# Four stacked attention layers: scores made once and turned by TensorE, or made twice and never turned

## The edit

The program is rewritten around another softmax. Units become groups: one group is four heads and all 256 queries of a slot. For a group,

- `row` makes the scores with the queries in the rows, 8 products a group, for the maximum alone. In s, x and 2 each head's product is 32 rows deep (its part of the stacked operands), in 3 it is 64 rows deep;
- VectorE reduces each to a column of maxima, and `split` writes the maxima as a high and a low part; TensorE turns the two blocks of maxima, and VectorE copies them to `shifts`;
- `turned_scores` makes the scores again with 128 keys in the rows and 256 queries in the columns, two heads (j) and two blocks of keys (c) at a time in two banks. The bank begins with the maximum, spread over all rows by a product with ones (or with `sel`); in s and 3 with the distance or the mask in bf16 through an identity before it;
- ScalarE takes the exponential of both banks in one instruction of 1,024 columns (in s two of 512), and its output is the operand of the value products: there is no transpose of the exponentials and no copy of them;
- the sums come out of the value products through columns of ones in the values (s, x, 2), from a product with ones (0), or from sums that GpSimd makes of four blocks and a product with ones (3). The reciprocal is exp(-ln(sum)) on ScalarE.

Value biases go through the output projections once (`fold`), so the transfer of the broadcast bias rows is gone. The stacked keys of x and 2 are made by one projection each, split by GpSimd, and spread over the rows by transfers through DRAM. The cutting of heads is gone. Glue steps are placed one tick or more after the step that each needs; a slot's rows start after its queries are ready.

```diff
-            def turn(u):
-                pe.wait_ge(exp_ready, u.n + 1)
...
-                for c in range(u.slot.chunks):
-                    mm = pe.transpose(ps_t[:, u.n % 2, c * P:(c + 1) * P], probs[:, u.n % 3, c * P:(c + 1) * P],
-                                      w("ident"))
-                mm.then_inc(probs_turned, 1)
...
+            def row(r):
+                g, s = r.group, r.group.slot
+                to = ps_r[:, r.n % R_BANKS, :]
+                if r.n >= R_BANKS:
+                    pe.wait_ge(row_free, r.n - R_BANKS + 1)
+                if r.shift:
+                    pe.wait_ge(split_done, 2 * g.n + 2)
+                    for qt in range(2):
+                        mm = pe.transpose(to[:, qt * P:(qt + 1) * P], maxima[:, qt, :], w("ident"))
+                    mm.then_inc(row_full, 1)
+                    return
...
+                    rows = slice(r.head * 32, (r.head + 1) * 32)
+                    pe.matmul(to[:, 0:s.keys], queries[s.b][rows, g.g, q], k_stack[s.layer][rows, g.g, k],
+                              start=True, stop=True, tile_position=(r.head * 32, 0)).then_inc(row_full, 1)
+
+            def turned_scores(item):
...
+                if s.layer in "3s":
+                    src = mask_turned[:, s.b * 4 + 2 * cc:s.b * 4 + 2 * cc + 2, :] if s.layer == "3" else dist_b[:, :, :]
+                    for j in range(2):
+                        pe.matmul(banks[j], ident_b[:, :], src, start=True, stop=False)
+                for j in range(2):
...
+                    pe.matmul(banks[j], lhs, shifts[rows, g.n % 2, :].unsqueeze(1).to_broadcast([rows.stop - rows.start, 2, SQ]),
+                              start=s.layer in "0x2", stop=False, tile_position=(rows.start, 0))
+                for c in range(2):
+                    for j in range(2):
...
+                            mm = pe.matmul(to, k_stack[s.layer][rows, g.g, key:key + P], queries[s.b][rows, g.g, :],
+                                           start=False, stop=(c == 1), tile_position=(at, 0))
+                mm.then_inc(turn_full, 1)
...
+            def value_products(v):
...
+                elif s.layer == "3":
+                    for c in range(4):
+                        p = probs[:, v.items[c // 2].e % RING, :, :, :]
+                        for j in range(2):
+                            at = v.pair * P + j * HW
+                            pe.matmul(o[j * HW:(j + 1) * HW, 0:SQ], vals3[:, s.b * 4 + c, at:at + HW], p[:, j, c % 2, :],
+                                      start=(c == 0), stop=(c == 3), tile_position=(0, j * HW))
+                    pe.wait_ge(presummed, 3 * (v.i + 1))
...
+            def turned(item):                                   # ScalarE
+                act.wait_ge(turn_full, item.m + 1)
...
+                        ins = act.activation(to, flat, ACT.Exp, scale=-1.0 if g.slot.layer == "3" else 1.0)
...
-            sp.dma_start(bv_sb, bv_rows.partition_broadcast(P)).then_inc(loaded, 16)
...
+        _parts = {"0": [(0, 0)], "s": [(0, 0), (1, 0)], "3": [(0, 0), (0, 1), (1, 0), (1, 1)]}.get(
+            _s.layer, [(0, 0), (1, 0), (0, 1), (1, 1)])
+        _t = _shift + 2
...
+        if (_s.layer, _s.b, _g) in QREADY:
+            _cur = max(_cur, QREADY[_s.layer, _s.b, _g].tick + 1)
```

More of the change, by code:

```diff
@@ L121 @@
[L121 to L149, removed]
@@ L171, in q_stacks @@
[L171 to L193, removed]
@@ L196 @@
[L196 to L227, removed]
-        else:
[L229 to L242, removed]
@@ L245, in ctx_norm @@
[L245 to L259, removed]
@@ L262, in keys3_steps @@
-def keys3_steps(chunks):
-    return [step for c in chunks for half in range(B)
-            for step in (("PE", "keys3", c, half), ("ACT", "keys3_bias", c, half))]
-def values3_steps():
-    return [step for half in range(2) for c in range(NC // P)
-            for step in (("PE", "values3", c, half), ("DVE", "values3_bias", c, half))]
-def load(t):
-    pv = tick(t - PV_LAG)
-    products = {"centre": 1, "variance": 1, "fc": 8}
-    glue = sum(products.get(step[1], 4) for _, step, _ in GLUE_AT[t] if step[0] == "PE")
-    return glue + (1 if pv and pv.n in GROUP_OF_END else 0)
@@ L313, with __init__ @@
-LAST_X = max(u.n for u in UNITS if u.slot.layer == "x")
-def program(nc, first_w, rest_w, early_w, cols, bv_rows, bv3_row, x_t, ctx_t, dist, mask, out):
+        self.groups = []
+class Group:
+    def __init__(self, slot, g, n):
+        self.slot, self.g, self.n = slot, g, n
+        self.t_items = []
+class Row:
+    def __init__(self, group, hp, qt, j, shift=False):
+        self.group, self.hp, self.qt, self.j, self.shift = group, hp, qt, j, shift
+        self.head = 2 * hp + j
+class Turned:
+    def __init__(self, kind, *args):
+        self.kind, self.args = kind, args
@@ new lines, with __init__, at @@
+class Values:
+    def __init__(self, group, part, items):
+        self.group, self.part, self.items = group, part, items
+class Step:
+    def __init__(self, eng, name, *args, after=(), pv=None, turned=None, b=0):
+        self.eng, self.name, self.args, self.b = eng, name, args, b
+        self.after, self.pv, self.turned = list(after), pv, turned
+ROW_AT, TURN_AT, PV_AT, STEPS = {}, {}, {}, []
+def at(step, tick):
+    step.tick = max([tick] + [s.tick + (0 if s.eng == step.eng == "PE" else 1) for s in step.after])
+    STEPS.append(step)
+    return step
@@ new lines, with chain, norm @@
+SLOTS = [Slot(layer, b) for layer in "0sx23" for b in range(B)]
+SLOT = {(s.layer, s.b): s for s in SLOTS}
+GROUPS, ready = [], {("0", 0): 1, ("0", 1): 1}
+last_glue, last_o, last_pair = [], [], []
+QREADY, OFREE = {}, {}
+def chain(b, tick, first, steps):
+    out = list(first)
+    for s in steps:
+        s.b = b
+        s.after += out
+        out = [at(s, tick)]
+    return out
+def norm(b, tick, first, g, e, dst):
+    return chain(b, tick, first, [
+        Step("PE", "centre"), Step("ACT", "square"), Step("PE", "variance"), Step("ACT", "log"),
+        Step("ACT", "rstd"), Step("DVE", "scale", g, dst), Step("DVE", "shift", e, dst)])
@@ new lines, in q_stacks @@
+def q_stacks(b, tick, first, w, src, bias, layer):
+    before, splits = list(first), []
+    lo = list(first)
+    for r in range(2):
+        pe = at(Step("PE", "q_stacks", w, src, r, after=before, b=b), tick)
+        scale = at(Step("DVE", "q_scale", bias, r, after=[pe], b=b), tick)
+        low = at(Step("ACT", "q_lo", r, after=[scale], b=b), tick)
+        split = at(Step("DVE", "q_split", r, after=[low], b=b), tick)
+        before = [scale]
+        splits.append(split)
+        for g in (2 * r, 2 * r + 1):
+            QREADY[layer, b, g] = split
+    return [splits[1]]
@@ new lines @@
+VSREADY, FC0 = {}, {}
+_cur = 1
+for _s in SLOTS:
+    _cur = max(_cur, ready[_s.layer, _s.b])
+    _last_o = None
+    for _g in range(1 if _s.layer == "0" else SG):
+        _group = Group(_s, _g, len(GROUPS))
+        GROUPS.append(_group)
+        _s.groups.append(_group)
+        if (_s.layer, _s.b, _g) in QREADY:
+            _cur = max(_cur, QREADY[_s.layer, _s.b, _g].tick + 1)
+        _units = [(0, qt, 0) for qt in range(2)] if _s.layer == "0" else [
+            (hp, qt, j) for hp in range(2) for qt in range(2) for j in range(2)]
+        for _hp, _qt, _j in _units:
+            while _cur in ROW_AT:
+                _cur += 1
+            ROW_AT[_cur] = Row(_group, _hp, _qt, _j)
+            _cur += 1
+        _shift = _cur + 1
+        while _shift in ROW_AT:
+            _shift += 1
+        ROW_AT[_shift] = Row(_group, 0, 0, 0, shift=True)
+        _group.shift = ROW_AT[_shift]
+        _parts = {"0": [(0, 0)], "s": [(0, 0), (1, 0)], "3": [(0, 0), (0, 1), (1, 0), (1, 1)]}.get(
+            _s.layer, [(0, 0), (1, 0), (0, 1), (1, 1)])
+        _t = _shift + 2
+        for _hp, _cc in _parts:
+            while _t in TURN_AT:
+                _t += 1
+            _item = Turned("scores", _group, _hp, _cc)
+            _item.tick = _t
+            TURN_AT[_t] = _item
+            _group.t_items.append(_item)
+            _t += 2
+        _ti = _group.t_items
+        if _s.layer == "0":
+            _vs = [Values(_group, 0, _ti)]
+        elif _s.layer == "s":
+            _vs = [Values(_group, 0, _ti)]
+        elif _s.layer == "3":
+            _vs = [Values(_group, 0, _ti[0:2]), Values(_group, 1, _ti[2:4])]
+        else:
+            _vs = [Values(_group, 0, _ti[0:2]), Values(_group, 1, _ti[2:4])]
+        for _v in _vs:
+            _t = _v.items[-1].tick + (3 if _s.layer == "3" else 2)
+            while _t in PV_AT:
+                _t += 1
+            _v.tick = _t
+            PV_AT[_t] = _v
+            for _item in _v.items:
+                _item.pv = _v
+            if _s.layer == "3":
+                _v.pair = 2 * _g + _v.part
+                _v.o_free = list(last_o)
+                _e = epilogue(_s.b, _t + 1, _v, "3", list(last_o), _v.pair)
+                last_o[:] = [_e]
+                if _v.pair == PAIRS - 2:
```

(103 more changed lines are left out.)

1174 lines of the change are left out of this document (599 added, 575 removed).

## What the kernel has to compute

```python
# L0: one head of width 128, no scaling
x = softmax(qp @ kp.T) @ vp + x
# L1: 16 heads of width 8; self-attention with a bias by distance, then cross-attention, then a gated MLP
scores = q @ k.T / sqrt(8) - slope[h] * abs(i - j)
x = layernorm(x + merge(softmax(scores) @ v) @ Wo.T + bo)          # 256 keys
x = layernorm(x + merge(softmax(q @ kx.T / sqrt(8)) @ vx) @ Wc.T)  # 512 keys
x = layernorm(x + (silu(a) * b_) @ w3.T + b3)
# L2: 16 heads of width 8 on layernorm(x) and layernorm(ctx), then an MLP
# L3: 16 heads of width 64, 512 keys, a boolean mask, then a projection, residual and layernorm
```

## Where the time went without the edit

| what | value |
|---|---|
| median of 3 runs | 491.32 us |
| profiled execution, its time | 489.04 us |
| its span in the trace | 486.9 us |
| PE (TensorE) busy | 441.7 us, 91% |
| DVE (VectorE) busy | 343.4 us, 71% |
| ACT (ScalarE) busy | 308.9 us, 63% |
| POOL (GpSimd) busy | 77.9 us, 16% |
| chain that ended last | PE 68%, DVE 11%, issue 9%, ACT 8% |
| mean granted TensorE clock | 0.992 of full speed |

### One profiled run, no edit

How to read it: one execution, slowest core, us unless ns; L and a number is a source line. 1 busy time by engine, 2 the same in 40 slices (tenths; PEclk the granted TensorE clock), 3 DMA queues, 4 the chain that set the end, 5 groups by cost and what they waited for, 6 DMA issues and landing times.

```text
span 486.9 us, 10644 instructions
## 1 busy us (share of the span) xinstructions
PE 441.7 (91%) x3650; PEld 302.1 (62%) x3650; DVE 343.4 (71%) x962; ACT 308.9 (63%) x839; POOL 77.9 (16%) x86
## 2 busy tenths in 40 slices
PE   1869899998999898998999989999899999999995
PEld 0446566764776576666766666676566666656663
DVE  0265877778988976579665898888766677567671
ACT  1223777758786868687777766775557645556651
POOL 0105500003700270101801009110001100000000
PEclk9997999999999999999999999999999999999999
DMA  8900000000000000000000000000000000000000
GB/s 280 380 1 2 1 2 2 1 2 1 1 2 1 3 2 1 1 1 2 1 2 1 1 1 2 1 2 2 1 1 1 2 2 0 1 1 3 1 12 11
DMA packets 2292, 8.97 MB, mean 18 GB/s; under 512 B 320, under 2 KB 1472, under 8 KB 1984
## 3 DMA queue, kind: packets, MB, share of 16 engines
q1 hardware_dynamic: 2240, 8.30, 4.6%
HBM read 8.04 MB, written 0.26 MB: 17 GB/s over the span
## 4 chain that ended last, share of the span: by engine, by line
PE 68%; DVE 11%; issue 9%; ACT 8%; DMA 1%; POOL 1%; SPq 0%; DVEq 0%; ACTq 0%
PE ps_t L507 16%; PE ps_o L527 13%; PE ps_s L499 9%; PE ps_s L488 7%; DVE neg_max L650 4%; PE ps_o L534 3%; ACT probs L815 3%; PE ps_g L560 2%; PE ps_p L603 2%; ACT probs_t L824 2%; PE ps_p L613 2%; PE ps_g L564 2%; PE ps_g L572 1%; PE ps_g L553 1%; PE ps_g L580 1%
## 5 line engine op out<-in xcount | busy, mean ns | idle before, releaser
L507 PEld LDWEIGHTS ps_t<-w_sb,probs 128*128 128x128 f32 x912 | 107.8, 141 | 62.2 <-ACT probs L815 28.5
L507 PE MATMUL ps_t<-w_sb,probs 128*128 128x128 f32 x912 | 140.6, 276 | 4.5 <-ACT probs_t L824 2.8
L815 ACT ACTIVATE probs<-biased,neg_max 128x256 f32<-128x256 f32 (+1 forms) x128 | 78.6, 614 | 79.6 <-DVE neg_max L662 79.2
L815 ACT ACTIVATE probs<-ps_s,neg_max 128x512 f32<-128x512 f32 x132 | 90.9, 689 | 59.6 <-DVE neg_max L650 58.2
L650 DVE TENSOR_REDUCE neg_max<-ps_s 128x1 f32<-128x512 f32 x132 | 89.1, 684 | 34.5 <-PE ps_s L499 34.3
L670 DVE COPY probs_t<-ps_t 128x512 f32<-128x512 f32 (+1 forms) x130 | 80.3, 618 | 0.6 <-issue 0.4
L917 POOL TENSOR_SCALAR q_split_heads<-q_all,col_sb 128x256 fp32r<-128x256 f32 x56 | 51.0, 932 | 148.1 <-DVE q_split_heads L741 148.1
L527 PE MATMUL ps_o<-probs_t,vals 128*8 128x128 f32 (+2 forms) x1312 | 67.2, 276 | 2.4 <-DVE attn_high L690 0.8
L824 ACT COPY probs_t<-ps_t 128x512 f32<-128x512 f32 (+1 forms) x130 | 67.3, 518 | 2.8 <-PE ps_t L507 2.8
L662 DVE CUSTOM_DVE_ANT_0 biased<-ps_s,neg_mask 128x512 f32<-128x512 f32 x64 | 43.8, 686 | 31.1 <-PE ps_s L488 31.1
L527 PEld LDWEIGHTS ps_o<-probs_t,vals 128*8 128x8 f32 (+2 forms) x1312 | 50.6, 111 | 15.8 <-issue 14.6
(11 more groups left out here) (118 smaller groups left out, 556.0 us busy)
## 6 DMA issues: line engine op xcount, KB each, us to landing
w_sb<-rest_w SPq DMA_DIRECT2D x1, 4096.0 KB, 18.0
vals<-early_w SPq DMA_DIRECT2D x1, 1344.0 KB, 8.8
ctx_sb<-ctx_t SPq DMA_DIRECT2D x1, 512.0 KB, 4.4
bv_sb<-bv_row SPq DMA_DIRECT2D x1, 512.0 KB, 18.5
w_sb<-first_w SPq DMA_DIRECT2D x1, 384.0 KB, 3.1
x<-x_t SPq DMA_DIRECT2D x1, 256.0 KB, 3.3
vals<-dist SPq DMA_DIRECT2D x1, 256.0 KB, 9.8
attn<-mask SPq DMA_DIRECT2D x1, 256.0 KB, 10.1
```

The source lines that it names most:

```text
L507: mm = pe.transpose(ps_t[:, u.n % 2, c * P:(c + 1) * P], probs[:, u.n % 3, c * P:(c + 1) * P], w("ident"))
L815: act.activation(probs[:, u.n % 3, 0:s.keys], src, ACT.Exp, bias=neg_max[:, u.n % 8:u.n % 8 + 1], scale=-1.0 if s.bias else 1.0, accum_out ...
```

## Expected

The prediction took TensorE, busy 91% of the span, to bound the kernel's middle. Its terms: 491 - 22 - 8 + 20 - 10 - 9 + 20 = 482 us, less 12 for fills: 470 us, range 436 to 506.

## Measured

Slower: a run takes 20.1% more time than it did.

The kernel after took 589.64 us (median of four runs, 587.77 to 593.94) beside 491.92 us for the kernel before on the same chip: 1.201 times as long, with a 95% interval of 1.193 to 1.209. So it is 98 us slower. Further down, three kernels with shallow products were run twice each, and their two executions differ by 2.5 to 3.7%, the longer one with the lower mean clock.

The account below looks back on a forecast made before the run.

Parts of the forecast that it names:

- TensorE bounds the kernel, so the sum goes by TensorE: Middle of the kernel: TensorE is busy 91% of the span, with VectorE and ScalarE staying under its 8 to 9 us a group.
- Each product costs what its columns cost in the kernel before: All matmuls: priced by columns, about 0.43 us for 512, with four such instructions over two row tiles at 1.13 us.
- The groups of the cross-attention and the third layer (x and 2) get cheaper, 22 us in all: 16 groups of x and 2: four turned items, 3.4 us, replace 32 transposes, 4.3 us; 1 to 2 us less each.
- The self-attention (s) gets 8 us cheaper: Self-attention s: the rows are narrower, -8 us.
- The last attention costs 20 us more: Eight groups of 3: mask, shift and float32 scores, about 1.7 us an item against 1.09 for transposes, plus sums; +20 us.
- Twelve fewer stacked key projections give 10 us: Stacked key projections: twelve fewer of them, -10 us.
- The wait of 9.3 us for the bias rows goes: Wait for the bias rows: the 9.3 us wait disappears, -9 us.
- Seams between the stages cost 20 us: Seams: the MLP's chain outlasts the other batch entry's 36 rows, and the first glue is longer; +20 us.
- Fewer, longer products have fewer fills, 12 us: TensorE: fewer, longer products have fewer fills, taken as another 12 us less.
- The strongest way to the other side: 32-row products don't overlap: 32-row products: no overlap like 64-row ones adds 30 to 50 us, about 510 us; slower overall had chance 0.26.

## Review

### Why the prediction was wrong

**The main cause.** The forecast was 470 us, faster; the time was 589.6 us. The main cause is TensorE's clock. The new score products are shallow, 32 rows for the scores and 2 rows for the maximum that is spread over a bank, and with them the granted clock fell from 0.992 to 0.825 of 2.4 GHz, with long stretches at the half level. With all of them 64 rows deep, and no wait, column or order changed, the kernel took 533.05 us at clock 0.941: 56.6 of the 98 us. With only the spread maximum or only the scores 64 deep it took 593.0 and 582.0 us in the faster of two executions. The kernel before, with the scores of three attentions made from 32 of their 128 rows, became slower by 67 to 88 us. In the longer execution, 67 us of this fell in the self-attention, where TensorE was busy for 15.00 of 15.00 us at clock 0.50; in the two attentions behind it the clock held at 1.00 with the same 32 rows, so depth isn't all that decides. The Trainium skill, in "TensorE: Matmul & The Clock Gate", section "What's actually happening", says that the clock is set by how busy TensorE has been of late, and names idle time as what lowers it. By that rule the clock should have held in that self-attention; the trace disagrees, and the measurement decides.

**The second cause** is work in the last attention. With the clock mostly back, the kernel with 64-row products was still 44 us slower than the kernel before, and outside the forecast's range. In its trace against that of the kernel before, the start is 15.8 us longer, the self-attention 9.5, the last attention 41.4, and the two attentions between are 7.6 and 13.4 us shorter. In the last attention the clock is full. The columns are the window in us, its length, busy us and instructions of TensorE, its weight loads, VectorE, ScalarE and GpSimd, and then the granted clock, the DMA share and GB/s:

```profile
352.90:381.70 28.80, 26.90 (x180) 13.76 (x176) 15.62 (x51) 9.45 (x11) 5.16 (x4) 1.00 0.01 1
381.70:492.00 110.30, 110.30 (x618) 56.08 (x618) 48.49 (x141) 33.97 (x53) 41.24 (x32) 1.00 0.01 2
492.00:532.60 40.60, 32.98 (x216) 18.05 (x212) 8.32 (x23) 13.15 (x21) 15.34 (x12) 0.99 0.01 4
```

So 138.3 us became 179.7 (192.1 as the kernel stands, its first 41 us at clock 0.66), and TensorE's busy time went from 131.0 to 170.2 us. The next rows say where. They count only the instructions on one tile and have the columns of TensorE, its weight loads and the engines that read the tile; first the kernel with 64-row products (turned scores; row scores and maxima; value products and sums), then the kernel before (transposes; scores; value products and reciprocals):

```profile
352.90:532.60 179.70, 67.57 (x414) 35.51 (x414) 37.98 (x38) 1.00 0.01 2
352.90:532.60 179.70, 54.30 (x147) 17.56 (x147) 47.21 (x74) 1.00 0.01 2
352.90:532.60 179.70, 41.74 (x372) 22.64 (x368) 8.16 (x19) 6.13 (x16) 1.00 0.01 2
```

```profile
348.60:486.90 138.30, 36.97 (x264) 28.49 (x264) 22.57 (x33) 18.61 (x33) 1.00 0.01 3
348.60:486.90 138.30, 36.73 (x128) 9.95 (x128) 43.84 (x64) 0.48 (x2) 1.00 0.01 3
348.60:486.90 138.30, 44.64 (x578) 33.38 (x577) 9.73 (x34) 8.48 (x34) 1.00 0.01 3
```

Turned scores with mask and spread maximum keep TensorE busy for 67.6 us, the last five items of the attention before among them, where the transposes took 37.0; rows and maxima 54.3 us instead of 36.7; value products and sums 41.7 instead of 44.6. What that bought was to be rid of a copy for which TensorE had waited 2.8 us in the whole kernel. Leaving out the mask's product and pairing the row scores gave back 9.2 us of the whole time.

Now the steps of the forecast, one by one.

- *TensorE bounds the kernel, so the sum goes by TensorE.* Right: it is busy for 89% of the span after as well, and with 105 us less work on ScalarE and 85 us less on VectorE the kernel is slower.
- *Each product costs what its columns cost in the kernel before.* This is the step that failed. All prices were taken from rows of 64 and 128 deep products in a kernel whose mean clock was 0.992. A price by columns holds only as long as the clock does, and the sum had no term for it: the same 643 matmuls of one attention kept TensorE busy for 113.7 us at clock 0.68 and for 85.2 us at 0.97.
- *The groups of the cross-attention and the third layer (x and 2) get cheaper, 22 us in all.* Near it at a nearly full clock (0.97 and 0.95): with 64-row products x and 2 took 206.8 us together, against 227.8 before. That the figures meet is in part luck, since these stages also hold half of the saved key projections and a longer seam. As the kernel stands they took 242.0.
- *The self-attention (s) gets 8 us cheaper.* Wrong: 84.7 became 102.4 us, and 94.2 even with 64-row products. With 128 rows it was 89.2 us at clock 0.87 with 13.8 us idle; full depth doesn't make it shorter than before. The forecast gave no working for the 8 us.
- *The last attention costs 20 us more.* The direction was right, the size was about half: 41 us with 64-row products. What was mis-sized: the row scores, for which the sum had no added cost, don't always find their partner beside them, so 64 of them took 50.9 us and not 36.8. Mask, spread maximum and scores took 1.74 to 1.83 us an item (two heads and two blocks of keys), where I had put 1.7.
- *Twelve fewer stacked key projections give 10 us.* The count held (16 products became 4), and the 16 had been busy for 17.3 us, so the size fits; no run takes this part by itself.
- *The wait of 9.3 us for the bias rows goes.* It became a wait of 8.0 us for another transfer, that of the small columns. Here the removal of one transfer of several gained 1.3 us.
- *Seams between the stages cost 20 us.* Of that order: the start is 13.4 us longer, and between the last row scores of x and the first of 2 lie 17.1 us, where there were 1.8; TensorE is busy with other work for 13.0 of them.
- *Fewer, longer products have fewer fills, 12 us.* Nothing in the traces shows it; it was a term without a row.
- *The strongest way to the other side: 32-row products don't overlap.* They do: four of 256 columns over two row tiles took 0.40 to 0.42 us where one takes 0.28, and where four took 0.63 with 128 rows. The Trainium skill, in the same page, section "Part 3: Packing small matmuls — row/col tiling", describes that overlap of row tiles and gives 3.07 times for four of 32 rows; this trace agrees that they overlap, in one place over all four row tiles: there, in the first line below, eight took 0.42 us, where four over two tiles took 0.40. What the forecast missed lay beside it: they overlap, and the clock falls.

```profile
266.73 0.42 PE L606 MATMUL ps_t<-q,k_x 32*128 32x256 f32 x8
...
268.58 0.40 PE L606 MATMUL ps_t<-q,k_x 32*128 32x256 f32 x4
```

What stays open: what the clock in s and in the start would be without gaps; why 32-row scores lower the clock in some attentions and not in others; whether it is the rows used or the size of the row tile; and how the parts add up, since one part alone was enough in 2 and not in x.

### What to carry to other kernels

When a change makes matmuls shallower, price them at both clock levels: read the granted clock beside the busy time after the first build, and if it fell while TensorE stayed busy, try the same columns with more rows (zeros or neighbours in the added ones) before anything else. Change all the shallow products at once in that trial: here one kind alone gained 0 to 8 us, and both together 56.6. Work moved from ScalarE and VectorE onto a TensorE that is 91% busy has to be cheaper there than what it removes, stage by stage; here it was so in x and 2 with 64-row products and not in the last attention. And the removal of one transfer is worth no more than its distance to the next one that the same wait covers, here 1.3 of 9.3 us.

### What the runs showed of the hardware

- A busy TensorE isn't always granted its full clock; shallow products lowered it here. In the kernel before with its scores cut to 32 rows the self-attention ran at 0.50 for over 100 us at 100% busy (float32 scores, two instructions each, among 128-deep transposes), where it ran at 0.97 with 128 rows. In the same trace two later attentions, with one fp32r instruction of 32 rows a head, ran at 1.00. The 64-row products of the last attention ran at 1.00 for 110 us without a gap, once those of the attention before it had gone for some microseconds.
- The parts don't add up simply. The cross-attention (x) ran at 0.68 with 32 and 2 rows, 0.68 with only the spread maximum deep, 0.77 with only the scores deep, 0.97 with both 64 deep and 0.98 with both 128 deep. The next attention (2), with the same score products, ran at 0.85, 0.96, 0.94, 0.95 and 1.00.
- Row tiles overlap, four 32-row tiles too: eight products of 256 columns over four tiles took 0.42 us, four over two tiles 0.40 us, one 0.28 us, and four of 128 rows 0.63 us, all at clock 1.00.
- At the full clock, 32-row scores between 128-row transposes weren't free either: in the kernel before with shallow scores, x took 118.7 us and 2 took 128.3, at clock 1.00, where they had taken 109.5 and 118.3. A score product and its four transposes, with nothing between, took 1.00 us or more to the next score product (1.02 us from 250.76 to 251.78), where some had taken 0.67 to 0.79 us (0.76 us from 170.37 to 171.13). That a change of the row tile delays the next product would fit; it wasn't tested by itself.
